# Attention steps written out, in the order of groups 0 1 2 3 0 1 2 0 3 1 2 3

## The diff under test

The loops over steps are written out, and every helper takes the step alone and finds its group in `ORDER`. Group 0's iterations stand at steps 0, 4, 7, group 1's at 1, 5, 9, group 2's at 2, 6, 10, group 3's at 3, 8, 11. `near(s)` holds where a group returns after three steps (7 and 11); the step ahead of it has another order on each engine. Group 0's routing is in steps 9 (residual, moments, `pick`), 10 (`count`, `shift`, `route`) and 11 (`probabilities`).

```diff
+    ORDER = [0, 1, 2, 3, 0, 1, 2, 0, 3, 1, 2, 3]
+    def prev(s): ...            # the step before s of the same group
+    LAST = [max(s for s in range(NS) if ORDER[s] == g) for g in range(G)]
+    def again(u):
+        return sum(v not in LAST for v in range(u))
+    def near(s):
+        return s < NS and prev(s) == s - 3
...
 # GpSimd
-            state_diff(0, 0)
-            with pool.Fori(2, NS - 2, G) as s0:
-                for k in range(G):
-                    step(s0 + k, (k + 2) % G)
-            state_diff(NS - 3, 1)
+            state_diff(0)
+            for s in range(2, NS - 3):
+                state_diff(s - 1)
+                if s - 2 not in LAST:
+                    rstd_state(s - 2)
+                    split_again(s - 2)
+            state_diff(NS - 4)
+            split_again(NS - 4)
...
             rstd_rows(0)
+            rstd_state(NS - 4)
+            state_diff(NS - 3)
             pool.wait_ge(S["zeroed"], 16 * E)
...
 # ScalarE
+            def step(s):
+                if s > 1 and s - 2 not in LAST:
+                    stats(s - 2)
+                if s:
+                    candidate(s - 1)
+                update_hi(s)
+                if near(s + 1):
+                    hidden_n(s)
+                    if s == NS - 2:
+                        rows(0)
+                    exps(s + 1)
+                else:
+                    if s < NS - 1:
+                        exps(s + 1)
+                    hidden_n(s)
+                gates_rz(s)
...
 # TensorE
+            def step(s):
+                if s > 1:
+                    turn_state(s - 2)
+                if near(s + 1):
+                    score(s + 1)
+                if s == NS - 2:
+                    pe.wait_ge(S["logit_ok"], 1)
+                update(s)
+                if s == 0:
+                    turn_scores(1)
                     rest()
-                    score(s + 2, (g + 2) % G)
+                if s + 2 < NS and not near(s + 2):
+                    score(s + 2)
+                if near(s + 1):
+                    gate_hn(s)
+                    turn_update(s)
+                    gates_h(s)
+                    turn_scores(s + 1)
+                    if s == NS - 2:
+                        ranks(0)
                 else:
-                    if more:
-                        score(s + 2, (g + 2) % G)
-                    turn_scores(s + 1, stats_before)
-                turn_update(s)
-                gate_hn(s, g)
-                gates_h(s, g)
+                    if s:
+                        turn_scores(s + 1)
+                    turn_update(s)
+                    gate_hn(s)
+                    gates_h(s)
+                    if s == NS - 3:
+                        logits(0)
                 gates_x(s)
...
 # VectorE
+            def step(s):
+                if near(s + 1):
+                    cand_arg(s - 1)
+                    mean_squares(s - 2)
+                    norm_update(s)
+                    scale_scores(s + 1)
+                    low_update(s)
+                    neg_max(s + 1)
+                    new_state(s - 1)
+                else:
+                    scale_scores(s + 1)
+                    cand_arg(s - 1)
+                    norm_update(s)
+                    neg_max(s + 1)
+                    low_update(s)
+                    new_state(s - 1)
+                    if s > 1:
+                        mean_squares(s - 2)
+                norm_probs(s + 1)
                 reset_gate(s)
...
+            s = NS - 3
+            scale_scores(s + 1)
+            residual(0)
             cand_arg(s - 1)
-            residual(0)
             norm_update(s)
-            neg_max(s + 1, 3)
+            neg_max(s + 1)
             low_update(s)
-            new_state(s - 1, 1)
-            norm_probs(s + 1, 3)
+            new_state(s - 1)
+            moments(0)
+            norm_probs(s + 1)
+            pick(0)
             reset_gate(s)
-            moments(0)
-            choose(0)
+
+            s = NS - 2
+            cand_arg(s - 1)
+            mean_squares(s - 2)
+            count(0)
+            norm_update(s)
             shift(0)
+            scale_scores(s + 1)
+            low_update(s)
+            neg_max(s + 1)
+            new_state(s - 1)
             route(0)
-            s, g = NS - 1, 3
+            norm_probs(s + 1)
+            reset_gate(s)
+
+            s = NS - 1
             cand_arg(s - 1)
             residual(1)
             probabilities(0)
             norm_update(s)
             moments(1)
-            choose(1)
+            pick(1)
+            low_update(s)
+            state_diff(s - 1)
+            new_state(s - 1)
             shift(1)
-            low_update(s)
-            state_diff(s - 1, 2)
-            new_state(s - 1, 2)
+            count(1)
+            reset_gate(s)
             route(1)
             probabilities(1)
-            reset_gate(s)
             cand_arg(s)
...
```

More of the change, by code:

```diff
@@ L41, in flamingo_block, with prev @@
     NS = G * NUM_ITERS
+    ORDER = [0, 1, 2, 3, 0, 1, 2, 0, 3, 1, 2, 3]
+    assert G == 4 and len(ORDER) == NS
+    def prev(s):
+        same = [u for u in range(s) if ORDER[u] == ORDER[s]]
+        return same[-1] if same else None
+    LAST = [max(s for s in range(NS) if ORDER[s] == g) for g in range(G)]
[3 more added lines that the diff above has]
+        return s < NS and prev(s) == s - 3
     CAP = -(-TOPK * B * K * 5 // (4 * E))
@@ L194, in flamingo_block @@
         hr_ps, hz_ps, hn_ps, xn_ps = bank[4:8]
-        def rank_ps(g):
-            return bank[3 if g else 0][:, 0:GB * TOPK * E]
+        logit_ps = bank[3][:, 386:386 + GB * E]
+        rank_ps = bank[3][:, 420:420 + GB * TOPK * E]
         def state_of(g):
@@ L384, in rstd_slots @@
                 pool.wait_ge(S["sqe_ok"], g + 1)
-                power(rstd[:, g * GB:(g + 1) * GB], sq0[:, g * GB:(g + 1) * GB], GB, S["rstd_ready"])
+                power(rstd[:, g * GB:(g + 1) * GB], sq0[:, g * GB:(g + 1) * GB], GB, S["rstd0_ready"])
             def rstd_ctx(g):
@@ L421, in _, with state_diff, rstd_state, split_again @@
                 split_first(g)
-            def state_diff(s, g):
+            def state_diff(s):
                 pool.wait_ge(S["cand_ready"], s + 1)
[L426 to L432, removed]
-                power(rstd[:, c], sms[:], GB, S["rstd_ready"])
-                pool.wait_ge(S["state_ready"], s - 1)
-                split_state((g - 2) % G, s + (G - 2))
-            state_diff(0, 0)
-            with pool.Fori(2, NS - 2, G) as s0:
-                for k in range(G):
-                    step(s0 + k, (k + 2) % G)
-            state_diff(NS - 3, 1)
+                pool.tensor_tensor(diff[:], state_of(ORDER[s]), cand[:], ALU.subtract).then_inc(S["diff_ok"], 1)
+            def rstd_state(u):
+                c = slice(ORDER[u] * GB, (ORDER[u] + 1) * GB)
+                pool.wait_ge(S["sms_ready"], again(u) + 1)
+                power(rstd[:, c], sms[:], GB, S["rstd_ready"])
+            def split_again(u):
+                pool.wait_ge(S["state_ready"], u + 1)
+                split_state(ORDER[u], G + again(u))
+            state_diff(0)
[6 more added lines that the diff above has]
+            split_again(NS - 4)
             def rstd_rows(g):
@@ L522, in _, with exps @@
                 take(i)
-            def exps(s, g):
-                par = g % 2
+            def exps(s):
                 act.wait_ge(S["nmax_ready"], s + 1)
-                if later(s):
+                if s > 1:
                     act.wait_ge(S["upd_done"], s - 1)
                 for j in range(GB):
-                    b = g * GB + j
-                    last = nc.scalar.activation(probs[:, par, j, :], turn_ps[0:M, j * K:(j + 1) * K], ACT.Exp,
+                    b = ORDER[s] * GB + j
+                    last = nc.scalar.activation(probs[:, s % 2, j, :], turn_ps[0:M, j * K:(j + 1) * K], ACT.Exp,
                                                 bias=nmax[:, j:j + 1], scale=rstd_c[:, b:b + 1],
@@ L535, in exps, with stats @@
                 last.then_inc(S["exp_done"], 1)
-            def stats(s):
-                act.wait_ge(S["state_turned"], s - 1)
-                act.wait_ge(S["sms_ready"], s - 2)
+            def stats(u):
+                act.wait_ge(S["state_turned"], u + 1)
+                if again(u):
+                    act.wait_ge(S["sms_ready"], again(u))
                 for j in range(GB):
@@ L548, in candidate, with update_hi, hidden_n @@
                 act.wait_ge(S["narg_ready"], s + 1)
-                if later(s, 1):
+                if s:
                     act.wait_ge(S["state_ready"], s)
                 nc.scalar.activation(cand[:], narg[:], ACT.Tanh, bias=cols[:, 2:3]).then_inc(S["cand_ready"], 1)
[L553 to L557, removed]
+            def update_hi(s):
                 act.wait_ge(S["updT_done"], s + 1)
-                if later(s, 1):
+                if s:
```

(149 more changed lines are left out.)

96 lines of the change are left out of this document (42 added, 54 removed).

## The computation

```python
def attention(slots, P, ...):                      # slots = layernorm(x), P = ctx: 16 x 128 x 128, 16 x 77 x 128
    Pn = rmsnorm(P, input_norm_w)
    k_proj, v_proj = Pn @ Wk.T, Pn @ Wv.T
    for _ in range(3):
        q_proj = rmsnorm(slots, slot_norm_w) @ Wq.T
        attn = softmax(einsum('bkd,bmd->bkm', q_proj, k_proj) * SCALE, axis=-2)
        attn = attn / (sum(attn, axis=-1, keepdims=True) + EPS)
        slots = gru_cell(einsum('bkm,bmd->bkd', attn, v_proj), slots, ...)
    return slots

x = x + tanh(g_xattn) * attention(layernorm(x), ctx, ...)
x = x + tanh(g_ffn) * moe(layernorm(x), Wg, W_in, W_out)
# moe: top 2 of softmax(x @ Wg); a token's place in its expert is a running count over all tokens;
# places past the capacity are dropped; hid = gelu(a) * g; results are weighted and added per token
```

## The kernel as it stood

| what | value |
|---|---|
| time, median of 3 runs | 254.25 us (254.07 to 257.88) |
| span of the profiled execution | 256.3 us |
| busy over the span: PE, DVE, ACT, POOL | 69%, 70%, 49%, 57% |
| granted TensorE clock, mean | 0.831 |
| the page's slices of 6.4 us, clock in tenths, from 90 us on | 9 9 9 7 9, then 5 from 122 us to 179 us |
| chain that ended last: PE, issue, DVE, POOL, DMA, ACT | 37%, 15%, 14%, 13%, 10%, 8% |
| largest line of that chain | POOL windows L453, 9% (the scatters) |
| POOL power of a group, rstd, L376 | x8, mean 1019 ns |
| ACT exponential of one batch, L532 | x48, mean 449 ns |
| PE state product, L775 | x36, mean 462 ns |

### One profiled run, no edit

One profiled execution on the slowest core, in us unless ns is written; L12 is line 12 of the kernel. 1 busy time (PEld: TensorE's weight loads), 2 busy tenths in 40 slices (PEclk: granted clock), 3 DMA queues, 4 the chain that ended last, 5 costly groups with the idle time before them and its releaser, 6 DMA issues.

```text
span 256.3 us, 4199 instructions
## 1 busy us (share of the span) xinstructions
PE 175.8 (69%) x1091; PEld 155.2 (61%) x1091; DVE 179.0 (70%) x656; ACT 126.3 (49%) x409; POOL 146.2 (57%) x149
## 2 busy tenths in 40 slices
PE   2764898998998989966877230002999999997000
PEld 1464777887887878855756220001998999986000
DVE  2889849999999999987768782000587788783264
ACT  4265175778786779652734405002465566664000
POOL 4564992186565776641287878750037777777600
PEclk9999799999999999979555555555699999999555
DMA  6999500000000000000011011113044544511778
GB/s 188 229 393 397 201 1 0 3 0 1 1 4 0 0 0 0 0 0 0 12 46 54 33 56 54 44 54 109 0 136 154 157 158 154 150 44 41 239 216 239
DMA packets 23186, 22.86 MB, mean 89 GB/s; under 512 B 2729, under 2 KB 17413, under 8 KB 23169
## 3 DMA queue, kind: packets, MB, share of 16 engines
q1 hardware_dynamic: 16629, 16.24, 19.9%
q0 software_dynamic: 2304, 4.33, 5.2%
q10 hardware_dynamic: 4236, 2.10, 3.0%
HBM read 11.36 MB, written 11.83 MB: 90 GB/s over the span
## 4 chain that ended last, share of the span: by engine, by line
PE 37%; issue 15%; DVE 14%; POOL 13%; DMA 10%; ACT 8%; POOLq 1%; DVEq 1%; SPq 0%; ACTq 0%
POOL windows L453 9%; PE bank L775 6%; PE bank L776 5%; PE bank L777 5%; PE bank L944 5%; PE bank L735 4%; ACT probs L532 3%; DVE rhn L1097 2%; DMA shares<-y,idx 2%; PE bank L745 2%; DMA late<-y,idx 2%; DMA late_in<-late 2%; POOL shares L474 2%; PE bank L761 2%; DMA x_tok<-in_x_dram 2%
## 5 line engine op out<-in xcount | busy, mean ns | idle before, releaser
L474 POOL DMA_INDIRECT shares<-y,idx x35 | 34.7, 991 | 29.9 <-ACT y L655 21.3
L453 POOL DMA_INDIRECT windows<-rows_sb,dest x32 | 33.0, 1031 | 14.5 <-issue 14.5
L775 PE MATMUL bank<-winT_hi,w_in_hi 128*128 128x384 f32 (+1 forms) x64 | 22.6, 353 | 3.0 <-DVE winT_lo L1385 1.9
L917 PE MATMUL bank<-ident,win 128*128 128x128 f32 x40 | 6.3, 292 | 24.6 <-DMA win<-windows 24.6
L532 ACT ACTIVATE probs<-bank,nmax,rstd_c 77x128 f32<-77x128 f32 x48 | 21.3, 449 | 1.8 <-DVE nmax L1065 1.8
L776 PE MATMUL bank<-winT_lo,w_in_hi 128*128 128x384 f32 (+1 forms) x64 | 20.4, 319 | 0.0
L777 PE MATMUL bank<-winT_hi,w_in_lo 128*128 128x384 f32 (+1 forms) x64 | 20.3, 317 | 0.0
L944 PE MATMUL bank<-wout_w,hid 128*128 128x128 f32 x160 | 20.3, 279 | 0.0
L917 PEld LDWEIGHTS bank<-ident,win 128*128 128x128 f32 x40 | 5.2, 151 | 24.9 <-DMA win<-windows 24.7
L1402 DVE TENSOR_TENSOR hid<-act_a,bank 128x384 f32<-128x384 f32 (+1 forms) x32 | 15.3, 485 | 7.0 <-ACT act_a L642 6.9
L642 ACT ACTIVATE act_a<-bank 128x384 f32<-128x384 f32 (+1 forms) x32 | 14.0, 437 | 12.6 <-PE bank L777 11.9
(11 more groups left out here) (183 smaller groups left out, 586.7 us busy)
## 6 DMA issues: line engine op xcount, KB each, us to landing
windows<-zeros SPq DMA_DIRECT2D x8, 340.0 KB, 6.3
win<-windows SPq DMA_DIRECT2D x8, 340.0 KB, 3.0
win_w<-in_L_ffn_W_in_dram SPq DMA_DIRECT2D x8, 256.0 KB
shares<-zeros SPq DMA_DIRECT2D x8, 256.0 KB, 4.6
x_tok<-in_x_dram ACTq DMA_DIRECT2D x4, 256.0 KB, 4.8
wout_w<-in_L_ffn_W_out_dram SPq DMA_DIRECT2D x8, 128.0 KB, 2.6
late<-zeros SPq DMA_DIRECT2D x4, 256.0 KB, 4.7
slots<-shares SPq DMA_DIRECT2D x4, 256.0 KB, 4.4
```

The lines of the kernel that those rows point to most:

```text
L453: pool.indirect_dma_start(windows, bass.IndirectOffsetOnAxis(dest[:, b, k:k + 1], 0), rows_sb[:, b, :], None, bounds_check=E * WIN - 1, oo ...
L474: pool.indirect_dma_start(rows_to, bass.IndirectOffsetOnAxis(idx[:, e % 2, c:c + 1], 0), y[:, e % 2, c, :], None, bounds_check=last_row, o ...
L775: nc.tensor.matmul(out, w_hi, x_hi, start=start, stop=False)
```

## On the chip

Run time went up by 4.7%.

The changed kernel takes 266.89 us (median of 4, 266.0 to 267.8) against 255.15 us for the one before (median of 4, 254.07 to 257.88): 1.047 times, 95% interval [1.039, 1.054], clearly slower. The profiled execution took 267.8 us, with a span of 266.0 us. Ratios given with an interval count, of each kernel, only the executions within 1.5% of its shortest.

The account below looks back on a forecast made before the run. GpSimd's line of 32 scatters was taken to set the end, starting about 5 us later: step 6 +5.5, step 9 +2.2, step 10 -2.1, a wait -0.63, overlap -0.75. Forecast 258.5 us against 255.15, range 252 to 264.

Parts of the forecast that it names:

- 5.5 us more for step 6: Step 6, ahead of group 0's return after three steps: about 13.3 us in a row against 7.76, so +5.5.
- 0.5 less around the routing: Steps 9 to 11: step 9 at +2.2 us, step 10 at -2.1, and a wait of 0.63 us gone.
- 0.75 less for overlap: Step 6: 0.75 us taken off for what of its chain may run under VectorE's own work.
- GpSimd's 32 scatters: Line into the windows that sets the end: 44.3 us after its first; the change pays only if it begins earlier.
- The single terms: Group 0's routing spread over two steps on VectorE: step 9 at +2.2 us, step 10 at -2.1.
- the wait ahead of the probabilities: VectorE's wait of 0.63 us before group 0's probabilities, claimed to go.
- one chain through GpSimd's power: Step 6: scores can't be scaled before GpSimd's power, 1.02 us; scaling estimated about 4 us into the step.
- the term for the rest of that chain: Step 6 behind the scaling: score through normalisation and reset in a row, bringing the step to about 13.3 us.
- The rival: TensorE, idle 4 us in step 6, falls to half clock through steps 7 and 8: 264 us; slower by over 2%, 0.40.

## Afterwards

### Why the prediction was wrong

The main cause of the slower time is step 6, the step ahead of group 0's return after three steps instead of four. Steps 5 and 6 together took 24.7 us instead of 15.6. When step 7's scores were computed from another group's older states, so that nothing of step 6 had to wait for group 0, the two steps took 15.5 us and the kernel 0.999 times the one before (1.005 by the median of all its executions), with all the rest of the change in place.

The prediction was 258.5 us, range 252 to 264: 5.5 us more for step 6, 0.5 less around the routing, 0.75 less for overlap. The measured time is 266.9. Point by point:

- That GpSimd's 32 scatters, the transfers of the routed rows, set the end and the change counts as a shift of the first one was right in the main: the first moved by 8.2 us, the last by 8.3, and the line kept its length; 1.4 us more came behind it.
- That spreading group 0's routing over steps 9 and 10 removes little was right: the forecast for both steps was +0.1 us, measured -1.0 (21.2 against 22.2). The single terms were less so: +2.2 and -2.1 were forecast, +3.0 and -4.0 measured. With the wait ahead of the probabilities, everything from step 7 to the first scatter gained 1.8 us; 0.5 had been forecast (0.6 less 0.1).
- That step 6 becomes one chain through GpSimd's power (the reciprocal root that scales the scores) was right, and so was the start of it: the scaling was put at 4 us into the step and came at 4.5.
- The step that failed is the term for the rest of that chain. Score, hidden gates, turns (transposes on TensorE), maximum, exponentials, normalisation and reset were put at about 9.3 us behind the scaling, in one sum without the single prices, for a step of 13.3; they took 11.6, and the step 16.1. Of the 0.75 us taken off for work that hides under VectorE's own, nothing shows: VectorE waited 9.2 of the 16.1 us. In all, steps 5 and 6 cost 9.1 us where 4.75 were forecast for step 6.
- What the term lacked is the price of two things at once. TensorE's queue holds the next score, which needs the scaling, ahead of the hidden gate and the turning of the update, which don't: VectorE then waited 4.93 us for the update's high part. With that score moved behind the turning of the scores, the wait was zero and steps 5 and 6 took 18.9 us, 5.8 less; part of it is the clock, which did not fall in step 6 then. And TensorE's clock fell, which the prediction named only as a rival: granted 0.80 of full speed in step 5 and 0.79 in step 6, and 1.00 again in step 7. With its waits filled by useless products the clock stayed at 1.00, step 6 took 2.4 us less and the two steps 21.75 us, 3.0 less, so the clock was 2.4 to 3.0 of the 9.1 us lost; with it at full speed 6.1 us of loss remained, in the chain and the order of work. The rival had it stay low through steps 7 and 8, which it did not.
- Step 5 was forecast unchanged, and its length is (8.62 us against 8.74). But it lost its score to step 6, so TensorE waited 1.00 and 0.74 us in it, and the clock fell there already. Whether it fell there went with how VectorE and GpSimd met at the end of step 3: in four of the seven traces of the changed kernel and its edits, those in which VectorE was held up there, it stayed at 1.00 in step 5. None of these four is of the changed kernel itself, and two of them also have more work for TensorE in step 5, so what the changed kernel would take with the clock up there is open.
- GpSimd's order had the smaller part: with the power ahead of the state difference alone, the wait for it (1.18 us) went and steps 5 and 6 took 21.6 us, of which a part is the clock in step 5 that this edit does not touch; with both orders mended they took 18.2. The 2.6 us that remain over the kernel before were left in that order too; that they are the candidate, scaling, maximum, exponentials and normalisation falling into one step instead of two is argued, no run isolated it.
- An early return need not cost 9 us. With both orders mended it cost the 2.6 us just named. And group 3 returns after three steps as well, at step 11, and step 10 ahead of it took 9.56 us with routing in it; VectorE's longest wait there was 0.50 us and the clock 1.00. In step 10 no next score stands in TensorE's queue and the power stands ahead of the state difference. The routing also fills waits there, so this agrees with the causes above and doesn't measure them.

Not settled: after the last scatter the profiled execution took 1.4 us more than before. In the six other traces that stretch took 86.3 to 88.0 us, against 85.95 in the one trace of the kernel before, and no run here separates a spread of the executions from an effect of the change on the experts. The medians differ by 11.7 us and the traces by 9.7. Every profiled execution with a time on record took 1.7 to 1.8 us more than its span, so by an estimate the profiled one of the kernel before, with a span of 256.3 us, took about 258 us, some 3 us above its median, and that of the changed kernel was 0.9 us above its own: this accounts for the 2.0 us.

### What to carry to other kernels

When a dependency comes back a step earlier, list for each engine what stands in its queue behind the first instruction that must now wait: work that doesn't need the late value belongs ahead of it, and here that place was worth 5.8 us of 9.1, the clock's part included. Price such a chain from its first wait to its last instruction, row by row and with no overlap taken off, and price TensorE's products behind a wait at both levels of its clock (here 0.39 and 0.63 us for 512 columns). Moving work earlier inside steps where one engine is nearly full gains only the waits it fills: 1.0 us for the two steps here, in which VectorE's idle time fell from 3.1 to 1.8 us. And before two traces are compared, see whether the steps ahead of the edit agree.

### What the runs showed of the hardware

TensorE's clock fell behind short waits. In step 5 of the changed kernel TensorE waited 1.00 and 0.74 us, and from 72 us on a product of 512 columns took 0.63 us instead of 0.39, that is 1.2 instead of 2.4 GHz, until about 76 us. In the two other traces with these waits, to 0.02 us, the granted clock of the step was 0.80 as well. With the same order in step 5 and one wait of 0.43 us in it, it stayed at 1.00 in two traces. A single wait of 0.98 us in step 10 of the changed kernel left it at 1.00 too.

VectorE and GpSimd hold each other up. The two timelines of the kernel before, VectorE's reset gate and GpSimd's split of the state, in two successive steps:

```profile
84.29 0.69 DVE L1097 SCALAR_TENSOR_TENSOR rhn<-tr,hnb 128x512 f32<-128x512 f32 x1
...
91.82 1.82 DVE L1097 SCALAR_TENSOR_TENSOR rhn<-tr,hnb 128x512 f32<-128x512 f32 x1 [0.26 <-ACT tr L575]
```

```profile
84.55 1.57 POOL L399 TENSOR_TENSOR state_hi<-slotsT,zeros 128x512 fp32r<-128x512 f32 x1
...
91.81 1.27 POOL L399 TENSOR_TENSOR state_hi<-slotsT,zeros 128x512 fp32r<-128x512 f32 x1
```

Where GpSimd starts 0.01 us earlier, VectorE's operation takes 1.82 us instead of 0.69; where VectorE is first by 0.26 us, it keeps its 0.69 and GpSimd's takes 1.57 instead of 1.27. The longer operation is 1.1 of the 1.8 us by which these steps differ (6.9 and 8.7 us, in turn); what makes the rest is not shown. Where both start almost together it goes either way: at the end of step 3 VectorE's took 0.69 us in the changed kernel, with GpSimd's starting 0.02 us later, and 1.82 us in the kernel with GpSimd's power moved ahead of the state difference in step 6, with GpSimd's starting 0.01 us later. Which of the next steps were the long ones went with that: step 4 took 8.7 us in the first and 6.9 in the second. The Trainium skill's page GPSIMD Engine Reference, section 1 (Specifications), says that GpSimd shares its SBUF interfaces with VectorE and contends with VectorE instructions that have two SBUF inputs; the reset gate has two, and the trace agrees.
